# The last tap of a short convolution moves from TensorE to VectorE

## The edit

Three of the four taps stay on TensorE. The last one, whose input is the unshifted sequence, is multiplied on VectorE: one instruction for each block takes the input from SBUF, times the tap's weight, plus the three taps' sum in PSUM, and writes to SBUF. ScalarE's evictions go; the bias goes into the silu, which is now four instructions, one for each block, each waiting for its block alone. The first step-size product waits for its blocks one by one. VectorE's slots are those that ScalarE's evictions had. Four of the sixteen diagonal matrices are no longer made. (The removed keys `shift0` and `shift1` were read nowhere.)

```diff
@@ -63,19 +63,20 @@
            94, 94, 94, 94)
 FRONT_SP = dict(load=7, second=18, rows=95)
 FRONT_PE = dict(turn0=18, in_=(19, 27, 35, 38, 38, 43, 43, 43), conv=(43, 48, 49, 53), step=(56, 79, 82, 88), b=79)
-FRONT_ACT = dict(apply0=14, turned0=14, put_in=(22, 27, 35, 36, 37, 41, 44, 44), put_conv=(44, 44, 44, 47), silu=55, pre=(57, 74, 79),
-                 b=78, exp=(57, 78, 79), onep=(64, 78, 80), log=(78, 79, 80))
+FRONT_ACT = dict(apply0=14, turned0=14, put_in=(22, 27, 35, 36, 37, 41, 44, 44), silu=55, pre=(57, 74, 79), b=78, exp=(57, 78, 79),
+                 onep=(64, 78, 80), log=(78, 79, 80))
 FRONT_POOL = dict(scale0=47, fix=(71, 72), du=(76, 76))
-FRONT_DVE = dict(moment0=1, shift0=1, pads=18, split0=11, lost=(75, 76, 78), delta=(78, 82))
+FRONT_DVE = dict(moment0=1, pads=18, split0=11, lost=(75, 76, 78), delta=(78, 82), conv=(44, 44, 44, 47))
 PE_AT = dict(turn0=-28, in_=(-26, -25, -25, -24, -23, -23, -23, -22), conv=(-21, -21, -19, -17), step=(-14, -11, -7, -2), b=-9,
              z=(10, 20, 28, 36), out=(38, 38, 38, 41), turn1=47, gate=(49, 50, 55, 55, 56, 56), up=(57, 59, 59, 60, 62, 62),
              down=(63, 63, 64, 65))
-ACT_AT = dict(apply0=-26, turned0=-26, put_in=(-23, -22, -22, -22, -21, -21, -19, -19), put_conv=(-16, -16, -15, -12), silu=-12,
-              pre=(-9, -8, -2, 1), b=-5, exp=(-9, -6, -2, 2), log=(-7, -4, -1, 4), copy=(9, 19, 26, 33), apply1=46, turned1=50,
-              gate=(53, 53, 58, 58, 60, 60), silu_g=61, onep=(-9, -5, -1, 4))
+ACT_AT = dict(apply0=-26, turned0=-26, put_in=(-23, -22, -22, -22, -21, -21, -19, -19), silu=-12, pre=(-9, -8, -2, 1), b=-5,
+              exp=(-9, -6, -2, 2), log=(-7, -4, -1, 4), copy=(9, 19, 26, 33), apply1=46, turned1=50, gate=(53, 53, 58, 58, 60, 60),
+              silu_g=61, onep=(-9, -5, -1, 4))
 POOL_AT = dict(scale0=-26, fix=(-6, -3, 2, 7), du=(-2, -1, 11, 18), scale1=45, gate_y=(16, 24, 33, 40))
-DVE_AT = dict(moment0=-32, shift0=-28, pads=-24, delta=(-6, -3, 1, 8), skip=(13, 21, 30, 38), residual=(39, 40, 40, 43), moment1=43,
-              shift1=48, hidden=(61, 61, 62, 62, 63, 63), residual4=(66, 66, 68, 69), lost=(-9, -5, -2, 3), split=(-26, 50))
+DVE_AT = dict(moment0=-32, pads=-24, delta=(-6, -3, 1, 8), skip=(13, 21, 30, 38), residual=(39, 40, 40, 43), moment1=43,
+              hidden=(61, 61, 62, 62, 63, 63), residual4=(66, 66, 68, 69), lost=(-9, -5, -2, 3), split=(-26, 50),
+              conv=(-16, -16, -15, -12))
 EARLY = 5
 PASSES = ((0, 0), (0, 1), (1, 0))
...
@@ -377,7 +378,7 @@
                 eng.wait_ge(small_loaded, 16 * 8)
                 eng.wait_ge(b_out_loaded, 16)
-                eng.wait_ge(s_taps, KI * TAPS)
+                eng.wait_ge(s_taps, KI * (TAPS - 1))
                 eng.wait_ge(w_in_low, 1)
                 eng.wait_ge(a_negated, 1)
                 eng.wait_ge(b_out_low, 3)
...
@@ -922,8 +923,8 @@
                     if k == 0:
                         pe.wait_ge(pads_zeroed, b + 1)
                         pe.wait_ge(in_put, b * 2 * KI + KI)
-                    for j in range(TAPS):
-                        mm = nc.tensor.matmul(ps[conv_bank[k]][:], tap_diag[:, k, j, :], xh_pad[:, k, j:j + L], start=(j == 0), stop=(j == TAPS - 1))
+                    for j in range(TAPS - 1):
+                        mm = nc.tensor.matmul(ps[conv_bank[k]][:], tap_diag[:, k, j, :], xh_pad[:, k, j:j + L], start=(j == 0), stop=(j == TAPS - 2))
                     mm.then_inc(conv_done, 1)
                 def steps(b, p, m):
...
@@ -948,9 +949,9 @@
                             pe.wait_ge(conv_put, 1)
                         else:
                             pe.wait_ge(y_skipped, (b - 1) * KI + 3)
-                    if m == 0:
-                        pe.wait_ge(xh_ready, b + 1)
                     for k in range(KI):
+                        if m == 0:
+                            pe.wait_ge(xh_ready, b * KI + k + 1)
                         mm = nc.tensor.matmul(ps[step_bank[m]][:], w_dt[:, k, m * P:(m + 1) * P], xh[p][:, k, :],
                                               start=(k == 0), stop=(k == KI - 1))
                     mm.then_inc(dt_done, 1)
...
@@ -1267,14 +1268,11 @@
                     dst = xh_pad[:, m, TAPS - 1:] if m < KI else z_silu[p][:, m - KI, :]
                     nc.scalar.activation(dst, ps[in_bank[m]][:], ACT.Identity, bias=b_in[:, m:m + 1]).then_inc(in_put, 1)
-                def put_conv(b, p, m):
-                    act.wait_ge(conv_done, b * KI + m + 1)
-                    nc.scalar.activation(xh[p][:, m, :], ps[conv_bank[m]][:], ACT.Identity, bias=conv_b[:, m:m + 1]).then_inc(conv_put, 1)
-
                 def silu_in(b, p):
                     nc.scalar.preload_act_table_set("silu_and_others")
-                    act.wait_ge(conv_put, b * KI + KI)
-                    nc.scalar.activation(xh[p][:], xh[p][:], ACT.Silu).then_inc(xh_ready, 1)
+                    for m in range(KI):
+                        act.wait_ge(conv_put, b * KI + m + 1)
+                        nc.scalar.activation(xh[p][:, m, :], xh[p][:, m, :], ACT.Silu, bias=conv_b[:, m:m + 1]).then_inc(xh_ready, 1)
                     act.wait_ge(in_put, b * 2 * KI + 2 * KI)
                     nc.scalar.activation(z_silu[p][:], z_silu[p][:], ACT.Silu).then_inc(z_ready, 1)
                     nc.scalar.preload_act_table_set("natural_log_exp_and_others")
...
@@ -1697,6 +1689,11 @@
                 def zero_pads(b):
                     nc.vector.memset(xh_pad[:, :, 0:TAPS - 1], 0.0).then_inc(pads_zeroed, 1)
+                def last_tap(b, p, m):
+                    dve.wait_ge(conv_done, b * KI + m + 1)
+                    nc.vector.scalar_tensor_tensor(xh[p][:, m, :], xh_pad[:, m, TAPS - 1:], conv_w[:, m, TAPS - 1:TAPS], ps[conv_bank[m]][:],
+                                                   ALU.mult, ALU.add).then_inc(conv_put, 1)
+
                 def split(b, w):
                     for k in range(KD):
                         dve.wait_ge(xt_high[w], b * KD + k + 1)
```

More of the change, by code:

```diff
@@ L1335, in part @@
                             put_in(b, p, m)
-                    for m in range(KI):
-                        if s == ACT_AT["put_conv"][m]:
-                            put_conv(b, p, m)
                     if s == ACT_AT["turned1"]:
@@ L1369, in front @@
                             put_in(0, 0, m)
-                    for m, v in enumerate(FRONT_ACT["put_conv"]):
-                        if s == v:
-                            put_conv(0, 0, m)
                     if s == FRONT_ACT["silu"]:
@@ L1757, in part @@
                     for k in range(KI):
+                        if s == DVE_AT["conv"][k]:
+                            last_tap(b, p, k)
                         if s == DVE_AT["lost"][k]:
@@ L1775, in front @@
                         split(0, 0)
+                    for m, v in enumerate(FRONT_DVE["conv"]):
+                        if s == v:
+                            last_tap(0, 0, m)
                     for k, v in enumerate(FRONT_DVE["lost"]):
```

## The computation

```python
xz = x @ W_in + b_in
xh, z = jnp.split(xz, 2, axis=-1)
xc = jnp.transpose(xh, (0, 2, 1))
xc = jax.lax.conv_general_dilated(xc, conv_w, window_strides=(1,), padding=[(d_conv - 1, 0)], ...,
                                  feature_group_count=d_inner)     # one filter of 4 taps per channel
xc = xc + conv_b[None, :, None]
xh = jax.nn.silu(jnp.transpose(xc, (0, 2, 1)))
A = -jnp.exp(A_log)
x_dbl = xh @ W_x + b_x
Bmat = x_dbl[..., d_state:]
delta = jax.nn.softplus(xh @ W_dt + b_dt)
# per step: h = exp(delta * A) * h + delta * B * xh ; y = h.sum(over the 16 states)
y = y + xh * D
y = y * jax.nn.silu(z)
return y @ W_out + b_out
```

## Baseline

| | us |
|---|---|
| time, median of three runs | 2951.19 |
| the profiled execution's own time | 2950.44 |
| its span | 2948.6 |
| TensorE busy, whole span | 2713.1 (92%) |
| VectorE busy, whole span | 2388.8 (81%) |
| GpSimd busy, whole span | 1848.3 (63%) |
| ScalarE busy, whole span | 1532.5 (52%) |
| 2000 to 2120 us: TensorE / VectorE / ScalarE / GpSimd busy | 116.1 / 102.2 / 83.4 / 98.4 |

### Its profile

The page is one execution under the profiler, slowest core; times in us unless marked ns, Lnnn a source line. Parts: engine busy times, 40 slices in busy tenths (PEclk is TensorE's granted clock), DMA queues, the critical chain, the costliest instruction groups (busy, mean ns, idle before and its releaser), DMA issues. The chain is left out here.

```text
span 2948.6 us, 38421 instructions
## 1 busy us (share of the span) xinstructions
PE 2713.1 (92%) x13060; PEld 2062.4 (70%) x13060; DVE 2388.8 (81%) x2579; ACT 1532.5 (52%) x2392; POOL 1848.3 (63%) x1048
## 2 busy tenths in 40 slices
PE   6899998999899877999999999999999999999978
PEld 5677777777777655676676766776767766667766
DVE  6888888888887268888888888888888988888882
ACT  3122212221221266767668677677686686776761
POOL 3333333324333078878887888878787878887890
PEclk8899999999999888999999999999999999999989
DMA  4000000000000011021021020110210210201100
GB/s 128 8 20 24 14 14 28 14 14 14 28 15 8 29 72 65 1 80 65 15 80 65 15 80 28 53 66 15 79 66 15 80 65 16 78 17 64 58 15 15
DMA packets 58240, 120.12 MB, mean 41 GB/s; under 512 B 8018, under 2 KB 35668, under 8 KB 58068
## 3 DMA queue, kind: packets, MB, share of 16 engines
q1 hardware_dynamic: 57268, 116.85, 11.1%
q10 hardware_dynamic: 800, 1.08, 0.1%
HBM read 100.62 MB, written 17.30 MB: 40 GB/s over the span
## 5 line engine op out<-in xcount | busy, mean ns | idle before, releaser
L1453 POOL TENSOR_TENSOR drive<-b_all,du 128x1024 f32<-128x1024 f32 x512 | 1232.3, 2422 | 222.9 <-DVE state L1687 221.4
L1687 DVE TENSOR_TENSOR_SCAN state<-pd,drive 128x1024 f32<-128x1024 f32 x512 | 1154.8, 2277 | 193.8 <-ACT pd L1248 151.2
L1248 ACT ACTIVATE pd<-delta,a_neg 128x511 f32<-128x511 f32 x1024 | 661.1, 683 | 184.5 <-DVE state L1687 183.9
L789 PEld LDWEIGHTS py<-ident,state 128*128 128x128 f32 x4096 | 476.6, 144 | 166.8 <-issue 84.2
L789 PE MATMUL py<-ident,state 128*128 128x128 f32 x4096 | 532.1, 279 | 58.7 <-DVE state L1687 51.9
L1412 POOL TENSOR_TENSOR prod<-prod 128x512 f32<-128x512 f32 x128 | 236.1, 1870 | 459.3 <-DVE prod L1606 459.3
L1207 ACT COPY quarters_in<-pc 128x512 f32<-128x512 f32 x64 | 37.5, 586 | 411.1 <-PE pc L658 411.1
L954 PE MATMUL pm<-xh,w_dt 128*128 128x512 f32 x512 | 231.7, 596 | 1.8 <-ACT xh L1277 1.8
L926 PE MATMUL pm<-m_hidden,tap_diag 128*128 128x512 f32 x512 | 227.7, 592 | 0.0
L1073 PE MATMUL pm<-wd,m_hidden 128*128 128x256 f32 x768 | 174.5, 381 | 17.8 <-DVE x_back L1730 16.9
L1606 DVE TENSOR_TENSOR prod<-quarters_in,spec 128x1024 f32<-128x1024 f32 x128 | 176.6, 1421 | 0.0
(11 more groups left out here) (165 smaller groups left out, 4881.9 us busy)
## 6 DMA issues: line engine op xcount, KB each, us to landing
b_all<-b_mid SPq DMA_DIRECT2D x128, 512.0 KB, 7.2
x_in<-in_L_attn_a_x SPq DMA_DIRECT2D x16, 512.0 KB, 3.9
x_mid<-x_res SPq DMA_DIRECT2D x16, 512.0 KB, 2.8
m_norm<-x_mid SPq DMA_DIRECT2D x16, 512.0 KB, 3.9
x_back<-x_mid SPq DMA_DIRECT2D x16, 512.0 KB, 3.9
out_x<-x_back SPq DMA_DIRECT2D x16, 512.0 KB, 2.9
tap_diag<-in_L_attn_a_filter_time ACTq DMA_DIRECT2D x1, 1024.0 KB, 6.9
hidden<-in_L_attn_b_W_in SPq DMA_DIRECT2D x1, 1024.0 KB, 4.8
```

The source lines that it names most:

```text
L789: mm = nc.tensor.matmul(ps_y[:, t * P:(t + 1) * P], state[u % STATES][:, j, t * P:(t + 1) * P], ident[:], start=(g == 0 and j == 0 and t = ...
L1248: e = nc.scalar.activation(decay[u % 2][:, j, 1:], delta[:, k, 1:], ACT.Exp, scale=a_neg[:, k, n:n + 1])
L1453: nc.gpsimd.tensor_tensor(drive[u % DRIVES][:], b_all[:, g * GN:(g + 1) * GN, :], du[:, k, :].unsqueeze(1).to_broadcast([P, GN, L]), ALU.m ...
L1687: nc.vector.tensor_tensor_scan(state[u % STATES][:].rearrange("p g n -> p (g n)"), decay[u % 2][:].rearrange("p g n -> p (g n)"), drive[u ...
```

## A guess before measuring

VectorE, not the busier TensorE, was taken to set the second stage's pace. About 0.2 us lost a sequence, 3 us in 15, with perhaps 2 us back from the first, led to 2952 us, range 2940 to 2964.

## Measured

The edit hardly moved the run time (-0.22%).

The changed kernel takes 2945.91 us (median of 15 runs, 2943.93 to 2947.46) against 2951.32 us for the kernel before beside it: a ratio of 0.9978, with a 95% interval of 0.9971 to 0.9985. It is faster by a fifth of a per cent. The two profiled executions differ by 4.5 us of span, 2948.6 against 2944.1.

The account below looks back on a forecast made before the run.

Parts of the forecast that it names:

- TensorE is the busiest engine but does not set the pace of the second stage: Second stage: TensorE, busy 116 us of every 120, looks like the bound (2898 us if so), but is not.
- The four taps take the place of two waits, 1.28 and 1.71 us, in the stretch of the convolution, a gain of 0.2 us: Second stage, convolution stretch: four tap operations on VectorE, about 2.8 us, replace 2.99 us of scan waits; gain 0.2 us.
- The last quarter of the silu starts late, a loss of 0.4 us: Second stage, behind the last tap: silu's rest through decays takes 5.1 instead of 4.7 us, 0.4 us lost.
- The net is a loss of about 0.2 us a sequence, 3 us in 15: Second stage, gain and loss together: about 0.2 us lost a sequence, 3 us over 15 sequences.
- The first sequence may give 2 us back: End of the first stage, where the first sequence's convolution lies: may give back 2 us.
- VectorE may also wait for the convolution or for GpSimd's drives and lose 0.8 us a sequence: Packed stretch, VectorE's in-order queue: strongest way to slower, 0.8 us a sequence, ending at 2963 us; slower by over 0.2%: 0.28.

## Afterwards

### Why the prediction missed the gain

The main cause of the measured outcome is the first sequence's convolution, which lies in the tail of the first stage. From there to the step-size products TensorE works without a gap, and taking a quarter of the convolution's products away shortened the way to the first scan from 47.41 to 43.97 us, by 3.44 of the 4.5 us between the two traces. With the first sequence alone changed the kernel took 2945.54 us against 2952.25 of the kernel before beside it, as fast as with the whole change (2945.91 against 2951.32). With the other 15 sequences alone changed it took 2949.57 us, and nearly all that its trace gained, 2.45 of 2.6 us, lay ahead of the first convolution, in instructions that the change leaves alone. From the first scan to the end all of these traces agree within 0.2 us: 1891.8 us before, 1891.6 with the whole change, 1891.7 and 1891.6 with its two parts.

The prediction was 2952 us with a range of 2940 to 2964. The time lies in the range, but the forecast was for no change and leaned a little to slower, while the kernel became faster by 0.15% to 0.29%. Step by step:

- *TensorE is the busiest engine but does not set the pace of the second stage.* Half right. Between 1300 and 1900 us its busy time fell from 578.5 to 566.6 us, and a sequence went from 116.11 to 115.95 us; with the first sequence alone changed, and the old work in all others, a sequence took 116.00, so not even these 0.16 us can be put down to the change. But TensorE's time is not worthless: with the last tap left out and nothing in its place a sequence took 113.55 us, 2.56 less for 3.4 us of products. The gain is there, and 2.40 us of it are given back by the way in which the tap comes in again.
- *The four taps take the place of two waits, 1.28 and 1.71 us, in the stretch of the convolution, a gain of 0.2 us.* The waits went, but one cause and the size were off. The prediction laid both on ScalarE, which waits in order for the convolution. That fits the second, ahead of whose decays ScalarE stood 3.31 us. The first was for sums of TensorE that stood behind 7.04 us of convolution in TensorE's own queue. One tap takes 724 ns, close to the 733 of the forecast (four of which are 2.93 us, not the 2.8 of its sum), but neighbours overlap, and the four added 2.41 us between the scans of units 12 and 21 (29.51 us less 5.26 of wait and the 21.84 of everything else, which are the 29.53 before less its three waits). Against 2.99 us of waits that is a gain of 0.58.
- *The last quarter of the silu starts late, a loss of 0.4 us.* Held; it was 0.56 (the wait ahead of the scan of unit 21 grew from 4.70 to 5.26 us). Moving this one tap ahead of one scan took the kernel to 2921.19 us, 1.75 us less for each sequence, so the order is the main price in the second stage.
- *The net is a loss of about 0.2 us a sequence, 3 us in 15.* This step failed, as the taps' cost was put too high. Gain and loss cancel: 29.53 against 29.51 us in the stretch, and 0.2 us in all from the first scan to the end.
- *The first sequence may give 2 us back.* This step failed too: the term was mis-sized, with no row of that stretch behind it. It was 3.44 us, all of TensorE's removed products, since in that tail nothing else is on the way. With no net loss in the second stage and 3.44 us here the sum would have been 2947.75 us.
- *VectorE may also wait for the convolution or for GpSimd's drives and lose 0.8 us a sequence.* It did not. VectorE waited for the convolution four times in all, in the first sequence, and for a drive once between 1100 and 2700 us, 1.3 us; the tap took 722 to 748 ns in all 64 instances. The Trainium skill says in "GPSIMD Engine Reference", Specifications, that VectorE and GpSimd share SBUF interfaces, with contention for VectorE's instructions with two inputs in SBUF. The trace agrees: the tap has one input in PSUM, while the step size, the same form with both in SBUF, took between 662 and 2843 ns.

The prediction saw that the second stage would give TensorE's time back and put nearly all of its sum there; what paid was a single execution outside the loop. The Trainium skill says in "Perfetto Trace Analysis", Identifying the Most-Contended Engine, that the busy share of matmuls "is not a good measure of how close you are to roofline", the least time that the hardware's peak rates allow for the work. No run here measures that distance. Nor did the 116.1 us in 120 that TensorE was busy tell who set the pace: 12 us of busy time fewer in 600 left a sequence at 115.95 us, against 116.11.

Beside the 3.44 us, 0.9 of the span's 4.5 us lie ahead of the first convolution and are within what six traces vary there. The 0.2 us of the second stage are a balance: 2.4 us less up to the fourteenth sequence, 2.3 us more in the last ones. With the first sequence alone changed, and so with the old work in the second stage, these are 1.0 and 1.0 us, so a part of both is not the change's; the rest was not taken apart.

### What to carry to other kernels

Work that is moved from one engine to another has two prices: the time on the new engine, and the place in that engine's queue at which its result is ready. Here the second was the larger: "the same slots" on VectorE meant one scan later than on ScalarE, which runs ahead of the scans, and one tap moved by one slot brought back 1.75 of the 2.40 us that a sequence had lost to the new way. And ask for each place where the changed code runs what sets the pace there: the one execution in the prologue, where the relieved engine had no gap, paid 3.44 us, and fifteen in the steady loop paid 0.2.

### What the runs showed that was not expected

The last sequences are 2 us longer in the three kernels in which VectorE takes the last tap in the second stage (156.4 to 156.6 us from the fourteenth to the sixteenth gate, the table load ahead of the feed-forward's silu) than in the kernel before and the one with the last tap left out (154.3 and 154.4), though no convolution is left there; with the first sequence alone changed it is 155.4. In the stretch from 32 to 44 us behind the fourteenth gate the granted TensorE clock was 0.86 in these three and 1.00 in the other three, so part of it ran at 1.2 instead of 2.4 GHz, and one set of state sums took 1.69 us in the changed kernel instead of 1.09 in the kernel before. TensorE was full in the 12 us before it in all six (12.00 of 12 us), and in these two kernels it idled 0.9 and 1.4 us at the start of the stretch. Why the clock fell in one group alone stays open.

The beginning of these kernels varies, too. Behind the same instructions on TensorE, VectorE and ScalarE the first convolution, a millisecond in, started anywhere from 1006.95 to 1009.40 us in six traces, so a difference of 0.1% between two of these kernels can't be read from the span of one trace each. What makes the difference stays open.
